# The order of slots in the last stage of a routed block: all folds first, mixed slots spread among plain ones

## What was changed

All 16 fold units now run before the first slot's bias. The slots are taken in the order of a list `turns`, in which 4 to 18 are the plain slots and 0 to 3 the mixed ones: 4, 5, 6, 0, 7, 8, 9, 10, 1, 11, 12, 13, 14, 2, 15, 16, 17, 18, 3. Buffers, banks and semaphores go by position. The loads now wait for the rows of all slots, where the first four needed those of the mixed ones only.

```diff
+        turns = list(range(NP, NSL))
+        for g in range(NP):
+            turns.insert((NP + 1) * g + NP - 1, g)
...
-            sp.wait_ge(middle_row_ready, 1)
+            sp.wait_ge(slot_row_ready, 2)
             sp.wait_ge(sorted_out, 16 * NT)
-            for s in range(NSL):
-                if s == NP:
-                    sp.wait_ge(slot_row_ready, 1)
+            for s in turns:
                 row = nc.sync.value_load(slot_row[0:1, s:s + 1], min_val=0, max_val=EMPTY0)
...
-            for s in range(NSL):
-                pool.wait_ge(o_done, s + 1)
+            for n, s in enumerate(turns):
+                pool.wait_ge(o_done, n + 1)
                 nc.gpsimd.indirect_dma_start(out_rows, bass.IndirectOffsetOnAxis(ap=srt_id[:, s, R_ID:R_ID + 1], axis=0),
...
-            for n in range(3, FIRST):
+            for n in range(3, NU - 2):
                 fold_hi_copy(n)
             slot_norm(0)
-            fold_hi_copy(FIRST)
+            fold_hi_copy(NU - 2)
             slot_hi(0)
             slot_norm(2)
-            fold_hi_copy(FIRST + 1)
-            slot_hi(1)
-            fold_hi_copy(FIRST + 2)
-            slot_hi(2)
-            slot_norm(4)
-            fold_hi_copy(FIRST + 3)
-            for s in range(3, NSL):
-                slot_hi(s)
-                if s % 2 == 0 and s + 2 < NSL:
-                    slot_norm(s + 2)
+            fold_hi_copy(NU - 1)
+            for n in range(1, NSL):
+                slot_hi(n)
+                if n % 2 and n + 3 < NSL:
+                    slot_norm(n + 3)
...
-            for n in range(11, FIRST):
+            for n in range(11, NU - 2):
                 fold_lo_part(n)
             slot_norm(1)
-            fold_lo_part(FIRST)
+            fold_lo_part(NU - 2)
             slot_lo(0)
             slot_norm(3)
-            fold_lo_part(FIRST + 1)
+            fold_lo_part(NU - 1)
             slot_lo(1)
-            slot_sum(0)
-            fold_lo_part(FIRST + 2)
-            slot_lo(2)
-            slot_norm(5)
-            slot_sum(1)
-            fold_lo_part(FIRST + 3)
-            slot_lo(3)
-            for s in range(4, NSL):
-                slot_lo(s)
-                slot_sum(s - 2)
-                if s % 2 == 0 and s + 3 < NSL:
-                    slot_norm(s + 3)
-            for s in range(NSL - 2, NSL):
-                slot_sum(s)
+            for n in range(2, NSL):
+                slot_lo(n)
+                slot_sum(n - 2)
+                if n % 2 == 0 and n + 3 < NSL:
+                    slot_norm(n + 3)
+            for n in range(NSL - 2, NSL):
+                slot_sum(n)
...
             slot_transposes(0)
-            fold_products(FIRST + 1)
+            fold_products(NU - 2)
             slot_transposes(1)
-            pe.wait_ge(bias_spread, 32)
-            middle_products(0)
-            fold_products(FIRST + 2)
-            slot_transposes(2)
-            middle_products(1)
-            fold_products(FIRST + 3)
-            slot_transposes(3)
-            middle_products(2)
-            slot_transposes(4)
+            fold_products(NU - 1)
             pe.wait_ge(slot_ids_ready, 1)
             ids = [nc.tensor.value_load(slot_ids[0:1, g:g + 1], min_val=0, max_val=(1 << ID_BITS * GROUP) - 1)
                    for g in range(WORDS)]
-            slot_transposes(5)
-            middle_products(3)
-            for s in range(NP, NSL):
-                slot_bias(s)
-                if s + 2 < NSL:
-                    slot_transposes(s + 2)
-                slot_products(s)
+            pe.wait_ge(bias_spread, 32)
+            pe.wait_ge(fold_hi_done, NU)
+            pe.wait_ge(fold_lo_done, NU)
+            for n in range(NSL):
+                slot_bias(n)
+                if n + 2 < NSL:
+                    slot_transposes(n + 2)
+                slot_products(n)
```

More of the change, by code:

```diff
@@ L258, in bass_flamingo_gated_block @@
         rank_ready, place_added, place_masked, place_ready = sems("rank_ready place_added place_masked place_ready")
-        counts_ready, route_step, slot_ids_ready, middle_row_ready, slot_row_ready, share_ready = sems(
-            "counts_ready route_step slot_ids_ready middle_row_ready slot_row_ready share_ready")
+        counts_ready, route_step, slot_ids_ready, slot_row_ready, share_ready = sems(
+            "counts_ready route_step slot_ids_ready slot_row_ready share_ready")
         z_act, z_dve, zT_ready, zT_hi_done, zT_lo_done, o_ready, o_half, o_done = sems(
@@ L276, in bass_flamingo_gated_block @@
         NG = NT // 2
-        FIRST = NU - 4
+        turns = list(range(NP, NSL))
+        for g in range(NP):
+            turns.insert((NP + 1) * g + NP - 1, g)
         def weights(n, part):
@@ L578, in norm2, with slot_norm, slot_hi @@
                                      scale=row[:, R_RS:R_RS + 1]).then_inc(y2_ready, 1)
-            def slot_norm(s):
+            def slot_norm(n):
+                s = turns[n]
                 act.wait_ge(slot_loaded[s], 16)
-                if s >= 4:
-                    act.wait_ge(zT_ready, s - 3)
-                nc.scalar.activation(y2[:, s % 4, :], srt[:, s, 0:D], ACT.Identity, bias=srt[:, s, R_NMR:R_NMR + 1],
+                if n >= 4:
+                    act.wait_ge(zT_ready, n - 3)
+                nc.scalar.activation(y2[:, n % 4, :], srt[:, s, 0:D], ACT.Identity, bias=srt[:, s, R_NMR:R_NMR + 1],
                                      scale=srt[:, s, R_RS:R_RS + 1]).then_inc(z_act, 1)
[L588 to L592, removed]
+            def slot_hi(n):
+                act.wait_ge(zT_ready, n + 1)
+                if n >= 4:
+                    act.wait_ge(o_ready, n - 3)
+                nc.scalar.activation(y2T[:, n % 4, 0, :, :], ps[:, T_BANKS[n % 2], 0:D].rearrange("p (k t) -> p k t", k=KD),
                                      ACT.Copy).then_inc(zT_hi_done, 1)
@@ L867, in route @@
                 nc.vector.scalar_tensor_tensor(out=slot_row[:, 0:NP], in0=upper[:, :], scalar=-float(P),
-                                               in1=first_by_pair[:, 0, :], op0=ALU.add, op1=ALU.add).then_inc(middle_row_ready, 1)
+                                               in1=first_by_pair[:, 0, :], op0=ALU.add, op1=ALU.add).then_inc(slot_row_ready, 1)
                 done(nc.vector.scalar_tensor_tensor(out=lower_n[:, :], in0=upper[:, :], scalar=-float(P), in1=by_pair[:, 1, :],
@@ L903, in route @@
                 nc.vector.tensor_scalar(slot_row[:, NP:NSL], slot_f[:, :], float(EMPTY0), None, ALU.add).then_inc(slot_row_ready, 1)
-                dve.wait_ge(slot_row_ready, 1)
+                dve.wait_ge(slot_row_ready, 2)
                 done(nc.vector.tensor_reduce(slot_f[:, :], ended, AX_X, ALU.add))
@@ L919, in route, with slot_norm, slot_lo, slot_sum @@
                 fold_lo_part(10)
-            def slot_norm(s):
+            def slot_norm(n):
+                s = turns[n]
                 dve.wait_ge(slot_loaded[s], 16)
-                if s >= 4:
-                    dve.wait_ge(zT_ready, s - 3)
-                nc.vector.tensor_scalar(y2[:, s % 4, :], srt[:, s, 0:D], srt[:, s, R_RS:R_RS + 1], srt[:, s, R_NMR:R_NMR + 1],
+                if n >= 4:
+                    dve.wait_ge(zT_ready, n - 3)
+                nc.vector.tensor_scalar(y2[:, n % 4, :], srt[:, s, 0:D], srt[:, s, R_RS:R_RS + 1], srt[:, s, R_NMR:R_NMR + 1],
                                         ALU.mult, ALU.add).then_inc(z_dve, 1)
[L929 to L939, removed]
+            def slot_lo(n):
+                dve.wait_ge(zT_hi_done, n + 1)
+                nc.vector.tensor_tensor(y2T[:, n % 4, 1, :, :], ps[:, T_BANKS[n % 2], 0:D].rearrange("p (k t) -> p k t", k=KD),
+                                        y2T[:, n % 4, 0, :, :], ALU.subtract).then_inc(zT_lo_done, 1)
+            def slot_sum(n):
+                s = turns[n]
+                dve.wait_ge(o_ready, n + 1)
+                if n % 2 == 0:
+                    dve.wait_ge(z_act, n // 2 + 1)
+                bank = ps[:, O_BANKS[n % 2], :]
                 if s < NP:
@@ L1207, in _, with slot_transposes, slot_columns, slot_bias @@
             counts()
-            for n in range(6, FIRST + 1):
+            for n in range(6, NU - 2):
                 fold_products(n)
[L1211 to L1214, removed]
+            def slot_transposes(n):
+                pe.wait_ge(z_dve if n % 2 else z_act, n // 2 + 1)
+                if n >= 2:
+                    pe.wait_ge(zT_lo_done, n - 1)
                 for k in range(KD):
-                    ins = nc.tensor.transpose(ps[:, T_BANKS[s % 2], k * P:(k + 1) * P], y2[:, s % 4, k * P:(k + 1) * P], ident[:, :])
+                    ins = nc.tensor.transpose(ps[:, T_BANKS[n % 2], k * P:(k + 1) * P], y2[:, n % 4, k * P:(k + 1) * P], ident[:, :])
                 ins.then_inc(zT_ready, 1)
[L1219 to L1222, removed]
+            def slot_columns(n):
+                if turns[n] < NP:
```

(30 more changed lines are left out.)

## The computation

```python
x = x + tanh(g_xattn[0]) * xattn(ctx_1024, layernorm(x))
# the second half:
xt = layernorm(x).reshape(-1, 256)                    # 2048 rows
idx = argmax(xt @ gate_w + gate_b, axis=-1)           # one of 8 experts a row
all_out = einsum('td,edh->teh', xt, expert_w) + expert_b
sel = einsum('te,teh->th', one_hot(idx, 8), all_out)
out = sel @ out_w + out_b
x = x + tanh(g_ffn[0]) * out
```

## Baseline

| what | value |
|---|---|
| time, median of 3 | 224.46 us (224.42 to 224.57) |
| the profiled execution | 224.36 us, its span 222.6 us |
| TensorE busy (PE) | 204.7 us, 92% |
| VectorE (DVE), GpSimd (POOL), ScalarE (ACT) | 164.1, 155.8, 112.9 us |
| granted TensorE clock from 184.5 to 213.4 us | 1.00 |
| fold unit on TensorE | 1.31 us, 12 matmuls |
| copies of a fold unit, ScalarE then VectorE | 0.47, then 0.48 us |
| slot rows of plain slots computed (L903) | starts 180.48 us |
| loads of slots on SyncE's queue, 19 | start at 180.69 us, 21.11 us in all |
| last of the sorting stores starts | 177.08 us |

### Profiler output for the unedited kernel

The page is one execution under the profiler, slowest core; times in us unless marked ns, Lnnn a source line. Parts: engine busy times, 40 slices in busy tenths (PEclk is TensorE's granted clock), DMA queues, the critical chain, the costliest instruction groups (busy, mean ns, idle before and its releaser), DMA issues.

```text
span 222.6 us, 5328 instructions
## 1 busy us (share of the span) xinstructions
PE 204.7 (92%) x1546; PEld 143.7 (65%) x1546; DVE 164.1 (74%) x521; ACT 112.9 (51%) x174; POOL 155.8 (70%) x203
## 2 busy tenths in 40 slices
PE   1999989999999999879799999999999999989960
PEld 1985434444444445768699888989988887546640
DVE  1699587988899989795886767767677876586740
ACT  2265595877778777816333443333435334345510
POOL 2348958989999876795968877878688700337773
PEclk9999999999999999999999999999999999999996
DMA  6999999990000320010024142131400224554221
GB/s 172 372 311 343 324 283 317 304 273 17 0 0 0 97 91 0 3 60 2 7 92 120 32 138 76 66 118 34 128 28 25 74 72 111 144 159 163 93 86 38
DMA packets 24180, 26.57 MB, mean 119 GB/s; under 512 B 2630, under 2 KB 22562, under 8 KB 24164
## 3 DMA queue, kind: packets, MB, share of 16 engines
q1 hardware_dynamic: 22212, 21.88, 33.4%
q0 software_dynamic: 1680, 4.22, 5.3%
q10 hardware_dynamic: 272, 0.26, 0.4%
HBM read 12.65 MB, written 13.76 MB: 119 GB/s over the span
## 4 chain that ended last, share of the span: by engine, by line
PE 71%; POOL 10%; DVE 9%; ACT 4%; issue 2%; DMA 2%; POOLq 1%; SPq 0%; DVEq 0%; ACTq 0%
PE ps L1115 26%; PE ps L1032 20%; PE ps L1091 9%; PE ps L1238 6%; POOL cT_hi L389 3%; PE ps L1216 2%; DVE smax L717 2%; POOL p_lo L393 2%; DMA xr<-in_x_dram 2%; ACT prob L534 2%; PE ps L1229 2%; PE ps L1125 2%; POOL cT_lo L391 1%; PE ps L1019 1%; PE ps L1135 1%
## 5 line engine op out<-in xcount | busy, mean ns | idle before, releaser
L1115 PE MATMUL ps<-cT_hi,p_hi 128*128 128x256 f16 x208 | 56.2, 272 | 2.4 <-POOL p_lo L393 1.4
L1115 PE MATMUL ps<-cT_hi,p_lo 128*128 128x256 f16 x194 | 52.8, 272 | 0.0
L1115 PE MATMUL ps<-cT_lo,p_hi 128*128 128x256 f16 x194 | 52.8, 272 | 0.0
L490 POOL DMA_INDIRECT out_dram<-p_lo x19 | 18.9, 995 | 22.5 <-DVE p_lo L945 17.4
L534 ACT ACTIVATE prob<-ps,nbias 128x2048 f32<-128x2048 f32 (+1 forms) x13 | 25.6, 1967 | 16.2 <-DVE nbias L720 12.7
L469 POOL TENSOR_SCALAR stage<-stage 128x512 f32<-128x512 f32 x16 | 23.8, 1490 | 13.0 <-ACT p_hi L554 8.5
L717 DVE TENSOR_REDUCE smax<-ps 128x2048 f32 (+2 forms) x12 | 27.5, 2292 | 5.2 <-PE ps L1032 5.1
L1032 PE MATMUL ps<-yT_hi,cT_hi 128*128 128x512 f16 (+1 forms) x104 | 28.7, 379 | 1.4 <-ACT prob L534 1.0
L1032 PE MATMUL ps<-yT_lo,cT_hi 128*128 128x512 f16 (+1 forms) x104 | 28.6, 379 | 0.0
L1032 PE MATMUL ps<-yT_hi,cT_lo 128*128 128x512 f16 (+1 forms) x104 | 28.6, 379 | 0.0
L537 ACT ACTIVATE p_hi<-prob 128x2048 f32 (+2 forms) x13 | 24.8, 1911 | 1.3
(11 more groups left out here) (175 smaller groups left out, 456.0 us busy)
## 6 DMA issues: line engine op xcount, KB each, us to landing
sorted_rows<-empty SPq DMA_DIRECT2D x4, 2201.5 KB, 21.8
stage<-in_L_ffn_expert_w_t_dram SPq DMA_DIRECT2D x8, 512.0 KB, 4.1
p_lo<-sorted_rows SPq DMA_DIRECT2D x19, 129.5 KB, 2.1
xr<-in_x_dram SPq DMA_DIRECT2D x3, 512.0 KB, 6.6
ctx<-in_ctx_dram SPq DMA_DIRECT2D x1, 1536.0 KB
stage<-in_ctx_t_dram SPq DMA_DIRECT2D x1, 768.0 KB, 8.6
stage<-in_ctx_t_dram SPq DMA_DIRECT2D x1, 577.0 KB, 9.5
xr<-in_x_dram SPq DMA_DIRECT2D x2, 256.0 KB, 4.1
```

Source lines behind the costliest of these rows:

```text
L490: nc.gpsimd.indirect_dma_start(out_rows, bass.IndirectOffsetOnAxis(ap=srt_id[:, s, R_ID:R_ID + 1], axis=0), srt[:, s, 0:D], None, bounds_c ...
L1115: ins = nc.tensor.matmul(ps[:, C_BANKS[b], 0:D], left[0:right.shape[0], j, bass.ds(i * P, P)], right, start=j == 0 and m == 0, stop=j == N ...
```

## On the chip

Slower: a run takes 0.62% more time than it did.

| | before | after |
|---|---|---|
| time, median of 4 beside each other | 224.44 us | 225.77 us (225.72 to 225.98) |
| ratio, 95% interval | | 1.0062 (1.005 to 1.0075) |
| span of the profiled execution | 222.6 us | 224.0 us |
| last slot products of TensorE end | 215.36 us | 217.99 us |
| first and last store of a slot start | 189.79, 218.46 us | 194.15, 219.83 us |

The kernel became 1.33 us slower. The last store moved by 219.83 - 218.46 = 1.37 us, and behind it there are 4.1 and 4.2 us (222.6 - 218.46 and 224.0 - 219.83), so the difference lies ahead of the last store. The granted clock from 185.5 to 218.0 us was 1.00 in the kernel after, as in the same stage before: the clock has no part in it.

The account below looks back on a forecast made before the run. TensorE and GpSimd's stores were taken to set the end: slots from 190.2, 26.2 us plus 0.3 stall to 216.6, sums 1.05, last store 217.7, 0.75 us sooner than 218.46; forecast 223.7 us, range 222.9 to 224.7.

Parts of the forecast that it names:

- TensorE has all folds behind it at 188.9: TensorE before the slots: fold 13 ends about 185.8, then two more folds and two transposes bring it there at 188.9 us.
- There it waits for both copies of the last fold: TensorE ahead of the first slot: copies of 0.47 + 0.48 us and about 0.3 of waking, slots begin at 190.2.
- The slots take 26.2 us and 0.3 of stall: TensorE's 15 plain and 4 mixed slots: 26.2 us, plus an estimated 0.3 of stall in all, ending near 216.6.
- The last slot's two sums add 1.05 us: Behind TensorE's end near 216.6: the mixed slot placed last has two sums, adding 1.05 us.
- The last store starts at once behind them: GpSimd's last store, behind the last slot's two sums: predicted to start near 217.7 us, 0.75 sooner than 218.46.
- GpSimd is no longer the limit, except for a few tenths at the end: GpSimd's stores: alone, starting at 191.9 and 1.29 us apart, it would reach its nineteenth at 215.1 us.
- The loads lose nothing: Loads start when the last scatter has landed, about when all slot rows are known (180.5), so no loss.
- The strongest way to the other side: Stalls behind mixed slots and drained queue, half a us each, five times, plus last sums: 225.1 us; slower by over 0.2%: 0.14.

## Afterwards

### Why the prediction was wrong

The forecast was 223.7 us, within 222.9 to 224.7 and faster than before; measured were 225.77 us, 1.33 us slower than the 224.44 of before.

The main cause of the measured outcome is that TensorE now stands still twice while it goes over from the folds to the slots: 1.04 us from 185.80 to 186.84, and 1.36 us from 190.13 to 191.49. With the first stretch removed alone, by issuing the first slot's norm one copy earlier on ScalarE, the kernel took 224.63 us, level with the 224.48 of before. With the second covered as well, by a mixed slot that needs only the first folds, it took 223.25 us, 0.5% below before. Both stretches together were worth 2.52 us. TensorE of the kernel before worked at both places: its norm came one fold unit earlier, and a mixed slot that needed only earlier units filled the time in which the last one was copied.

Step by step:

- TensorE has all folds behind it at 188.9. This is the step that failed. The sum let folds 14 and 15 follow fold 13 without a wait, with the first transposes between. It got there at 190.13. I had priced the new order on TensorE alone and had not asked what the norm ahead of these transposes now waits for: ScalarE makes it behind the copy of fold 13, and that copy needs fold 13 finished. The diff shows it: ScalarE's norm went behind the copy of unit 13, and TensorE's transposes directly behind the products of the same unit. Before they were one unit apart.
- There it waits for both copies of the last fold, 0.95 us and 0.3 of waking. Right: 1.36 us for 1.25.
- The slots take 26.2 us and 0.3 of stall. Right: from 191.49 to 217.99 are 26.5 us, with waits of 0.14, 0.05 and 0.14 behind mixed slots. That the sum fits to a tenth is in part luck. The products of three mixed slots took 1.29 us in place of 1.40; against that, a bias behind a wait adds 0.28 in place of 0.21, four times, and the products with no transposes ahead of them 0.78 in place of 0.66.
- The last slot's two sums add 1.05 us. Right: 217.99 to 219.04.
- The last store starts at once behind them. Missed, by 0.74 us. The store started 0.79 us after the sum, as it does in all these runs where GpSimd has had to wait for a sum. In the kernel before, the last store was one of sixteen back to back, and none of this could show there; but its first store had it, at 189.79 us behind a sum that ended at 188.97.
- GpSimd is no longer the limit, except for a few tenths at the end. It came out so, by a thin margin: GpSimd was ready for the last store at 218.38 + 1.29 = 219.67, 0.16 us ahead of its start, where the forecast had 2.6 (217.7 - 215.1). The 215.1 let the first store start at 191.9 and all others follow without a gap. It started at 194.15, and ahead of the stores of the first three mixed slots there were gaps of 1.0, 0.7 and 0.5 us.
- The loads lose nothing. They did start 0.98 us later (181.67 for 180.69), but in the kernel after no engine is shown waiting for one, so the time lost nothing.

Adding up: the last store was put at 217.7 and came at 219.83, 2.1 us later. About 1.2 of this are the norm's wait, with transposes that no longer overlap the fold ahead of them (188.9 to 190.13), 0.1 the longer wait for the copies, 0.7 the start of the store, and 0.1 rounding. Added to the forecast, the norm's 1.2 alone give 224.9 us, outside the range and slower than before, and the store's 0.7 alone 224.4, level with before.

The strongest way to the other side that the prediction named, 225.1 us, was nearer in number, but not in cause: it priced stalls behind mixed slots and the drained queue at half a us each, five times. The stalls came to 0.33 us in all, and the wait for the last copies was 0.1 longer than in the sum. The norm's wait was in neither.

The spreading of the mixed slots did help. With all folds first and the mixed slots still ahead of the plain ones the kernel took 226.56 us, 0.8 more than with them spread. And a last mixed slot is not the burden it seems: with the last three mixed slots moved forward, the last of them by three positions, the kernel took 226.68 us, 0.9 more, as three stores had to follow its gap.

The Trainium skill, "Perfetto Trace Analysis", section "Optimization Strategies", advises that where TensorE sits idle for others, the engine that blocks it is the one to mend. This case agrees: one ScalarE norm placed earlier gave 1.14 us.

### What to carry to other kernels

When work is reordered on one engine, redo the sum for each value that it consumes there: which instruction of another engine makes it, what stands ahead of that one in its own program, and when the newest of those can be ready. Here a norm that stood one fold unit ahead of its transposes came to stand behind the copy of the very unit that they follow, and TensorE waited for a copy and a norm, 1.04 us.

Work that needs only a part of the results belongs at a seam where everything else must wait for the last of them. And behind a producer's slowest piece, count all that the consumer still has to do: in these runs a slot of 2 us did the least harm where the fewest stores of 1.29 us followed it, or, one of them, ahead of all others, where it covered a wait.

### What the runs showed of the hardware

- An indirect store on GpSimd (128 rows of 1 KB) costs 1.29 us from start to start where stores queue, about 0.98 of it recorded work. If GpSimd waits for the sum, the store starts about 0.8 us after the sum's end (193.34 to 194.15, 218.55 + 0.49 to 219.83; with three plain slots at the end 215.64 + 0.48 to 216.92), where a queued store starts 0.30 behind the record before it. The profile names no releaser for the store at 219.83; that it waited for its sum is read from this distance, which is 0.80 in both runs with the early norm too (217.89 to 218.69, 216.50 to 217.30). What GpSimd does in that time the trace does not show.
- The chain of waits shows of a matmul only what sticks out behind the one before. The first two transposes have 0.44 us there behind the idle stretch and 0.22 in the run in which they had not to wait. In TensorE's timeline they are 0.44 and 0.38 us long, and 0.44 also in the plain slots, without any idle time ahead. So the stretch costs its idle time and the lost overlap; a slower start of TensorE is not shown.
- The releaser that the profile names can be a bystander. Ahead of the first transposes it named VectorE's copy, on the row of their weight load ScalarE's norm; moving that norm alone took the whole wait away.
